# A four-block graph network: the recurrent candidate summed in PSUM, and a multi-head stage of one array strip per head

**Profiler page.** One profiled execution on the slowest core, in us unless ns is written; L12 is line 12 of the kernel. 1 busy time (PEld: TensorE's weight loads), 2 busy tenths in 40 slices (PEclk: granted clock), 3 DMA queues, 4 the chain that ended last, 5 costly groups with the idle time before them and its releaser, 6 DMA issues. The chain is left out here.

```text
span 1800.2 us, 31454 instructions
## 1 busy us (share of the span) xinstructions
PE 1633.8 (91%) x10634; PEld 1223.1 (68%) x10634; DVE 1448.3 (80%) x3408; ACT 1222.9 (68%) x2368; POOL 689.2 (38%) x873
## 2 busy tenths in 40 slices
PE   4898998989989898998989989899998989989896
PEld 2576776857667586776867768576675867768575
DVE  3698787887878888787887878878787887878875
ACT  2758667586776767668676675867768686675853
POOL 1243442425434243342524424253343534425243
PEclk8999999999999999999999999999999999999998
DMA  2001000010100101000010100101001010000000
GB/s 83 19 1 42 7 30 19 1 41 6 36 10 6 35 6 41 6 17 29 0 41 6 31 16 0 41 6 41 6 11 30 6 41 6 23 24 1 13 1 12
DMA packets 57646, 35.54 MB, mean 20 GB/s; under 512 B 2944, under 2 KB 53376, under 8 KB 57600
## 3 DMA queue, kind: packets, MB, share of 16 engines
q1 hardware_dynamic: 55728, 33.76, 6.3%
q10 hardware_dynamic: 1872, 1.19, 0.2%
HBM read 26.48 MB, written 8.45 MB: 19 GB/s over the span
## 5 line engine op out<-in xcount | busy, mean ns | idle before, releaser
L917 POOL TENSOR_TENSOR HTL<-HT,HTH 128x512 fp32r<-128x512 f32 x160 | 206.2, 1289 | 394.2 <-DVE HTH L1135 306.0
L923 POOL TENSOR_TENSOR XN<-XT,HT 128x512 f32<-128x512 f32 x160 | 222.3, 1389 | 120.8 <-ACT XT L766 120.8
L902 POOL TENSOR_TENSOR VE<-MV,EPSILON 128x4 f32<-128x4 f32 x128 | 35.0, 273 | 566.3 <-DVE MV L1012 566.3
L763 ACT ACTIVATE XT<-P,BRZ 128x512 f32<-128x512 f32 x160 | 110.4, 690 | 171.6 <-PE P L543 171.4
L503 PE MATMUL P<-HTH,WHHH 128*128 128x512 f32 x480 | 215.1, 448 | 0.0
L504 PE MATMUL P<-HTH,WHHL 128*128 128x512 f32 x480 | 189.3, 394 | 0.0
L1108 DVE SCALAR_TENSOR_TENSOR T<-P,BHH,XT 128x512 f32<-128x512 f32 x160 | 119.0, 744 | 79.1 <-ACT XT L763 79.1
L748 ACT ACTIVATE SC<-SC 128x512 f32<-128x512 f32 x256 | 146.7, 632 | 48.8 <-DVE SC L1062 48.1
L522 PEld LDWEIGHTS P<-A,H 128*128 128x128 f32 x1280 | 164.2, 191 | 15.4 <-ACT H L776 3.5
L1062 DVE TENSOR_TENSOR SC<-P,ADJT 128x512 f32<-128x512 f32 x256 | 162.8, 684 | 11.9 <-PE P L465 11.9
L522 PE MATMUL P<-A,H 128*128 128x128 f32 x1280 | 168.9, 275 | 0.0
(11 more groups left out here) (117 smaller groups left out, 4205.4 us busy)
## 6 DMA issues: line engine op xcount, KB each, us to landing
XIN<-in_x SPq DMA_DIRECT2D x32, 256.0 KB, 2.8
ADJ<-in_adj SPq DMA_DIRECT2D x32, 256.0 KB, 2.8
CAP<-cap_dram SPq DMA_DIRECT2D x32, 256.0 KB, 3.2
out<-OUT SPq DMA_DIRECT2D x32, 256.0 KB, 2.3
SC<-in_w2t ACTq DMA_DIRECT2D x1, 320.0 KB, 3.5
SC<-in_wiht ACTq DMA_DIRECT2D x1, 192.0 KB, 3.8
SC<-in_whht ACTq DMA_DIRECT2D x1, 192.0 KB, 4.9
W<-in_w ACTq DMA_DIRECT2D x2, 64.0 KB, 4.8
```

Source lines behind the costliest of these rows:

```text
L917: pool.tensor_tensor(S.HTL[:, :, :], S.HT[:, :, :], S.HTH[:, :, :].bitcast(F32), ALU.subtract).then_inc(S.s_htl, 1)
L923: pool.tensor_tensor(S.ZH[:, :, :], S.ZG[:, :, :], S.HT[:, :, :], ALU.mult)\
```

**Starting point.**

| measure | value |
|---|---|
| time, median of 3 runs | 1796.95 us (1794.92 to 1798.59) |
| span of the profiled execution | 1800.2 us |
| own time of the profiled execution | not recorded apart from its span |
| TensorE matmul, busy | 1633.8 us (91%) |
| TensorE weight load, busy | 1223.1 us (68%) |
| VectorE, busy | 1448.3 us (80%) |
| ScalarE, busy | 1222.9 us (68%) |
| GpSimd, busy | 689.2 us (38%) |
| mean granted clock of TensorE | 0.978 |

**Reference program.**

```python
def _L1(x, adj, W, b, C):                     # multi-head, H = 8, ATN = 16
    xt = einsum('bni,hio->bhno', x, W) + b[None, :, None, :]
    xC = einsum('bhno,hpo->bhnp', xt, C)
    scores = einsum('bhnp,bhmp->bhnm', xC, xt)
    alpha = tanh(scores * adj[:, None, :, :])
    heads = einsum('bhnm,bhmo->bhno', alpha, xt)
    return transpose(heads, (0, 2, 1, 3)).reshape(B, N, -1)

def gru_cell(m, h, w_ih, w_hh, b_ih, b_hh):   # after agg = A^T (h @ weight[l]), l = 0..4
    i_r, i_z, i_n = split(m @ w_ih.T + b_ih, 3)
    h_r, h_z, h_n = split(h @ w_hh.T + b_hh, 3)
    r, z = sigmoid(i_r + h_r), sigmoid(i_z + h_z)
    n = tanh(i_n + r * h_n)
    return (1.0 - z) * n + z * h
```

**Modification.** In the GRU layer VectorE writes the reset product back into the PSUM bank it was read from, and the three candidate products of the input share (formerly into another bank, right behind the gates) are accumulated onto it, in a stage of their own behind the other slot's aggregation; ScalarE's tanh reads the bank. The input addition and the 1-z pass go; the new state is z h - (z-1) n.

In the multi-head stage xC comes from the normed input by a product W C made once at the start, and the node-major features by a product with W instead of a transpose, their bias added by VectorE. ScalarE's second (rounded) copy of the features, the doubled YTH copies and the two copies of XN go; YTL is made once a tile. Scores are made one head at a time, 32 rows by 128 columns, and weighing and tanh each take two banks (1024 elements) in one instruction. The copy of a count ahead of each norm's means also goes.

```diff
@@ multi-head, TensorE
             def head_features_c(S, i, t):
-                pe.wait_ge(S.s_xh, TILES * i + t + 1)
-                pe.matmul(S.P[1 + t][:, :, :], C1[:, t, :], S.XT[:, t, :, :],
+                if t == 0:
+                    pe.wait_ge(S.s_hat, 2 * i + 2)
+                else:
+                    pe.wait_ge(S.s_x1, GROUP * (i + 1))
+                pe.matmul(S.P[0 if t else 3][:, :, :], W1C[:, t, :], S.HAT[:, :, :],
                           start=True, stop=True).then_inc(S.s_yt_ps, 1)
-            def turn_head_features(S, i):
...
-                        last = pe.transpose(bank[:, b, :], S.XT[:, t, b, :], IDENT[:, :])
...
+            def head_features_natural(S, i):
+                pe.wait_ge(S.s_xs, TILES * i + 1)
+                for b in range(GROUP):
+                    last = pe.matmul(S.P[1][:, b, :], S.HAT[:, b, :], W1R[:, :],
+                                     start=True, stop=True)
+                last.then_inc(S.s_xn_ps, 1)
...
-                for b in range(HALF):
+                for b in range(GROUP):
                     for y, start in ((S.YTH, True), (S.YTL, False)):
-                        for r in range(PAIR):
-                            rows = slice(PAD * PAIR * r, PAD * PAIR * (r + 1))
-                            last = pe.matmul(S.P[PAIR * t + r][:, PAIR * b:PAIR * b + PAIR, :],
-                                             S.XTS[rows, t, HALF * k + b, :],
-                                             y[rows, t, HALF * k + b, :, :],
-                                             start=start, stop=not start)
+                        for q in range(PAIR * j, PAIR * j + PAIR):
+                            rows = slice(PAD * q, PAD * q + PAD)
+                            last = pe.matmul(S.P[q][:, b, :], S.XTS[rows, t, b, :],
+                                             y[rows, t, b, :], start=start, stop=not start)
                 last.then_inc(S.s_sc_ps, 1)
@@ GRU, TensorE
-                pe.matmul(S.P[0][:, :, :], VH[:, l, 2, :], S.AGH[:, :, :], start=True, stop=False)
-                pe.matmul(S.P[0][:, :, :], VL[:, l, 2, :], S.AGH[:, :, :], start=False, stop=False)
-                pe.matmul(S.P[0][:, :, :], VH[:, l, 2, :], S.AGL[:, :, :], start=False, stop=True)\
-                    .then_inc(S.s_in_ps, 1)
+
+            def candidate(S, i, l):
+
+                pe.wait_ge(S.s_t, LAYERS * i + l + 1)
+                pe.matmul(S.P[1][:, :, :], VH[:, l, 2, :], S.AGH[:, :, :],
+                          start=False, stop=False, skip_group_check=True)
+                pe.matmul(S.P[1][:, :, :], VL[:, l, 2, :], S.AGH[:, :, :],
+                          start=False, stop=False, skip_group_check=True)
+                pe.matmul(S.P[1][:, :, :], VH[:, l, 2, :], S.AGL[:, :, :],
+                          start=False, stop=True, skip_group_check=True).then_inc(S.s_in_ps, 1)
...
                 at(turn_new, second, n - 1, 0)
                 at(gates_hidden, second, n - 1, 1)
                 at(aggregate, second, n - 1, 1)
+                at(candidate, first, n - 1, 1)
                 at(gates_low, second, n - 1, 1)
                 at(gates_input, second, n - 1, 1)
@@ ScalarE
             def features(S, i, t):
+
                 act.wait_ge(S.s_xt_ps, TILES * i + t + 1)
-                act.activation(S.XT[:, t, :, :], S.P[1 + t][:, :, :], ACT.Identity,
-                               bias=B1[:, t:t + 1]).then_inc(S.s_xt, 1)
-                act.activation(S.XTS[:, t, :, :], S.P[1 + t][:, :, :], ACT.Identity,
-                               bias=B1[:, t:t + 1]).then_inc(S.s_xh, 1)
+                act.activation(S.XTM[:, t, :, :].bitcast(F32R), S.P[1 + t][:, :, :], ACT.Identity,
+                               bias=B1L[:, t:t + 1], scale=LOWER[:, 0:1]).then_inc(S.s_xm, 1)
...
-                for p in range(PAIR):
-                    act.activation(S.YTH[:, t, :, p, :], S.P[1 + t][:, :, :], ACT.Identity,
-                                   scale=SHARE[:, p:p + 1]).then_inc(S.s_yt, 1)
-
-            def features_natural(S, i):
-                for t, bank in ((0, S.P[0]), (1, S.P[3])):
-                    act.wait_ge(S.s_xn_ps, TILES * i + t + 1)
-                    act.copy(S.XN[:, t, :, :], bank[:, :, :]).then_inc(S.s_xn, 1)
-
-            def alphas(S, i, k, q):
-                act.wait_ge(S.s_sc, QUADS * (2 * i + k) + q + 1)
-                act.activation(S.SC[:, q, :, :, :], S.SC[:, q, :, :, :], ACT.Tanh)\
+                act.activation(S.YTH[:, t, :, :], S.P[0 if t else 3][:, :, :], ACT.Identity,
+                               bias=BY[:, t:t + 1]).then_inc(S.s_yt, 1)
+
+            def alphas(S, i, t, j):
+                act.wait_ge(S.s_sc, QUADS * i + PAIR * t + j + 1)
+                two = slice(PAIR * j, PAIR * j + PAIR)
+                act.activation(S.SC[:, two, :, :], S.SC[:, two, :, :], ACT.Tanh)\
                     .then_inc(S.s_alpha, 1)
...
             def gate_n(S, i, l):
-                act.wait_ge(S.s_u, LAYERS * i + l + 1)
-                act.activation(S.NG[:, :, :], S.T[:, :, :], ACT.Tanh, bias=BIH[:, 2:3])\
+                act.wait_ge(S.s_in_ps, LAYERS * i + l + 1)
+                act.activation(S.NG[:, :, :], S.P[1][:, :, :], ACT.Tanh, bias=BIH[:, 2:3])\
                     .then_inc(S.s_ng, 1)
@@ VectorE
-                dve.tensor_copy(S.COUNT[:, norm, :], S.STAT[:, norm, :, 0]).then_inc(rows, 1)
+                dve.sem_inc(S.s_counted, 1)
...
+                two = slice(PAIR * j, PAIR * j + PAIR)
+                both = S.ADJT[:, :, :].unsqueeze(1).to_broadcast([128, PAIR, GROUP, 128])
+                dve.tensor_tensor(S.SC[:, two, :, :], S.PP[:, two, :, :], both, ALU.mult)\
+                    .then_inc(S.s_sc, 1)
...
-                for p in range(PAIR):
-                    dve.scalar_tensor_tensor(out=S.YTL[:, t, :, p, :], in0=S.P[1 + t][:, :, :],
-                                             scalar=SHARE[:, p:p + 1],
-                                             in1=S.YTH[:, t, :, p, :].bitcast(F32),
-                                             op0=ALU.mult, op1=ALU.subtract).then_inc(S.s_yl, 1)
+                dve.scalar_tensor_tensor(out=S.YTL[:, t, :, :], in0=S.P[0 if t else 3][:, :, :],
+                                         scalar=BY[:, t:t + 1], in1=S.YTH[:, t, :, :].bitcast(F32),
+                                         op0=ALU.add, op1=ALU.subtract).then_inc(S.s_yl, 1)
+
+            def features_natural(S, i):
+                dve.wait_ge(S.s_xn_ps, i + 1)
+                dve.tensor_tensor(S.XN[:, :, 0:HEADS * HEAD], S.P[1][:, :, :],
+                                  B1R[:, :].unsqueeze(1).to_broadcast([128, GROUP, HEADS * HEAD]),
+                                  ALU.add).then_inc(S.s_xn, 1)
...
-                dve.scalar_tensor_tensor(out=S.T[:, :, :], in0=S.P[1][:, :, :],
+                dve.scalar_tensor_tensor(out=S.P[1][:, :, :], in0=S.P[1][:, :, :],
                                          scalar=BHH[:, 2:3], in1=S.R[:, :, :],
                                          op0=ALU.add, op1=ALU.mult).then_inc(S.s_t, 1)
 
-            def one_minus_z(S, i, l):
-                dve.wait_ge(S.s_zg, LAYERS * i + l + 1)
-                dve.tensor_scalar(S.OMZ[:, :, :], S.ZG[:, :, :], -1.0, 1.0, ALU.mult, ALU.add)\
-                    .then_inc(S.s_omz, 1)
-
-            def n_input(S, i, l):
-
-                dve.wait_ge(S.s_t, LAYERS * i + l + 1)
-                dve.wait_ge(S.s_in_ps, LAYERS * i + l + 1)
-                dve.tensor_tensor(S.T[:, :, :], S.P[0][:, :, :], S.T[:, :, :], ALU.add)\
-                    .then_inc(S.s_u, 1)
-
             def n_share(S, i, l):
 
-                dve.wait_ge(S.s_omz, LAYERS * i + l + 1)
                 dve.wait_ge(S.s_ng, LAYERS * i + l + 1)
-                dve.tensor_tensor(S.Q[:, :, :], S.NG[:, :, :], S.OMZ[:, :, :], ALU.mult)\
+                dve.scalar_tensor_tensor(out=S.Q[:, :, :], in0=S.ZG[:, :, :], scalar=1.0,
+                                         in1=S.NG[:, :, :], op0=ALU.subtract, op1=ALU.mult)\
                     .then_inc(S.s_q, 1)
```

More of the change, by code:

```diff
@@ L71, in __init__ @@
         self.ADJT = tile("ADJT")
[L73 to L78, removed]
-        self.OT = sb(f"OT{n}", [128, TILES, GROUP, 128])
[L80 to L92, removed]
+        self.XTM = sb(f"XTM{n}", [128, TILES, GROUP, 128])
+        self.XTS = sb(f"XTS{n}", [128, TILES, GROUP, 128], F32R)
+        self.YTH = sb(f"YTH{n}", [128, TILES, GROUP, 128], F32R)
+        self.YTL = sb(f"YTL{n}", [128, TILES, GROUP, 128], F32R)
+        self.XN = sb(f"XN{n}", [128, GROUP, HEADS * HEAD + PAD - HEAD])
+        self.OT = sb(f"OT{n}", [128, TILES, GROUP, 128])
+        self.SC = sb(f"SC{n}", [128, QUADS, GROUP, 128])
+        self.ZRAW = self.SC[:, 0]
+        self.Z = self.SC[:, 1]
+        self.E = self.SC[:, 2]
+        self.ET = self.SC[:, 3]
+        self.R, self.ZG = self.XTM[:, 0], self.XTM[:, 1]
         self.NG, self.Q = self.OT[:, 0], self.OT[:, 1]
+        self.ZH = tile("ZH")
```

(135 more changed lines are left out.)

133 lines of the change are left out of this document (34 added, 99 removed).

**Effect.** The kernel now needs 6.9% more time.

The changed kernel takes 1921.76 us (median; 1916.82 to 1924.51), the kernel before 1796.43 us beside it: a ratio of 1.0695, 95% interval 1.0673 to 1.0718. It is slower by 125 us, 7.8 us in each of the 16 rounds.

What follows compares the result with a forecast made beforehand. The prediction took TensorE to bound the recurrent layers, ScalarE the multi-head stage and VectorE scoring. Terms of +1.5, -4 and zero gave -2.5 us a round, -40 us over 16 rounds: 1757 us, 1705 to 1808 in 8 of 10 cases.

Steps and rivals of the forecast that it cites:

- the loss of 0.15 us for each slot-layer: GRU layers: candidate products wait for VectorE's reset product, mostly covered; 0.15 us in each of ten slot-layers, +1.5 us a round.
- The strongest rival: GRU layers: TensorE stands for a whole VectorE pass, 0.69 us, per slot-layer; +46 us, 1843 us; slower had chance 0.20.
- 4 us a round from the multi-head stage: Stage before scoring, taken as ScalarE-bound: 7.9 us a round leaves ScalarE, half taken as gain, -4 us a round.
- the expected zero: Scoring, VectorE-bound: as many elements weighed in half the instructions, TensorE gets twice as many, shorter products; zero change.
- The GRU additions and 1-z passes: Recurrent layers: ten 1-z passes and ten input additions leaving VectorE each round lie off the TensorE-bound path.

**Why it was wrong.**

**The main cause of the measured outcome is the new order of TensorE's products in the GRU, made for a candidate that has to wait for the reset product (VectorE's r times the hidden share).** The three candidate products went behind the other slot's aggregation, and two sets of transposes of a new H went behind the other slot's gate products. With that order alone undone (candidate behind its own gates, transposes ahead, the input share added by VectorE again, all else as changed) the kernel took 1793.26 us instead of 1921.76. The products used to lie right behind a slot's gates and filled 0.7 us of TensorE there, while ScalarE's two sigmoids and the copy of H and VectorE's new H were made. Moved behind the other slot's aggregation, they leave that gap open, and they come late themselves: in the middle layers the tanh starts 2.15 us after the end of the reset product, where 0.76 us was the least with the products behind the gates. The two slots' layers no longer hide each other's chains: in the middle layers the time from one slot's r product to the other's (a slot-layer) is 5.5 us with the order undone and 6.0 to 6.4 us as changed. In the GRU part of a round, from the copy of HTH that opens it to the first slot's X3, TensorE has no product under way for 4.3 us; before and with the order undone it is at most 0.03 us.

**The step that failed: the loss of 0.15 us for each slot-layer, 1.5 us a round.** It was mis-sized: 7.7 us a round were measured. The forecast counted only the wait for the reset product, and there it was not far off: with that wait taken away and the place kept the kernel took 1906.35 us, 15 us less, 0.9 us a round. What it left out is that products which move also stop covering what they covered before, and that what depends on them comes later: the tanh, the new H and its transposes. TensorE busy 13.00 us of 13 was read as a bound by the number of its products, when it showed an order in which three products happened to lie just where two other engines needed 0.7 us.

**The strongest rival's price was right and its mechanism wrong.** It had TensorE standing for a whole pass of VectorE in each slot-layer, 6.9 us a round; the GRU lost 7.7. But of 149.6 us over the run in which TensorE's weight loads in the GRU waited for other engines, the reset product ended only 26.4. The time it gave, 1843 us, was too low mostly since it still counted 4 us a round back from the multi-head stage.

**The second step that failed: 4 us a round from the multi-head stage.** The forecast took half of what leaves ScalarE, 7.9 us a round. ScalarE, busy 5.00 us of 5 ahead of scoring, was relieved (over the run busy 1222.9 us before, 1104.6 us after). But with the granted clock at 1.00 (2.4 GHz) throughout, the time ahead of the scores, from the first slot's X3 on, fell only from 22.8 to 22.3 us: 0.5 us. The first scores then stand for VectorE's last results, the YTL passes and the bias addition to XN, 1.4 us a round (21.8 us over the run), where they stood 1.1 us for ScalarE's copy of XN before (16.8 us). ScalarE's relief became a wait for VectorE. In the mean over the rounds even the 0.5 us is gone, since the changed kernel had rounds with the clock at 1.2 GHz for longer, in which the rest of the round took 50.2 to 50.4 us instead of 47.3. Why those falls of the clock came wasn't tested.

**What held.** In scoring the expected zero held: from the first score to the last weighing it takes 18.65 us before and 18.64 us after, at a clock of 1.00. Weighing fell from 162.8 to 153.4 us busy, and VectorE's waits for the scores rose from 11.9 to 44.9 us, as each piece is twice as large. TensorE needs longer for the scores, 117.7 us busy over the run instead of 101.1.

The GRU additions and 1-z passes lay nearly off the path, as forecast. In a 13 us stretch of the GRU VectorE lost 4.1 us of its 11.75 us busy, and the GRU got no faster. With the order of TensorE undone and the 1-z passes gone, the GRU part took 59.5 us a round against 60.1 before. The additions were not removed apart from the move.

**My first explanation fell as well.** It said that one loop sets the layer: r product, two sigmoids, copy of H, aggregation, candidate, gates. Putting the copy of H ahead of the z sigmoid did shorten four middle slot-layers by 0.32 to 0.34 us as that loop asks, but the kernel took 1936.62 us, 15 us more, because in the last layers the next round's similarities stood for the z sigmoid. Putting the rounded aggregate ahead of the tanh left the GRU part at 67.8 us a round, with the waits passed to other producers. With the candidate moved ahead of the aggregation it took 1914.3 us, 8 us less, where 50 were expected. So several chains end within a few tenths of a microsecond of each other, and none alone is the bound.

What is shown is the sum, 128 us, by undoing: 8.2 us a round in the GRU part. Of these 8.2, 0.6 came back with the candidate ahead of the aggregation, and another 1.4 with the first slot's last candidate moved up too (1874.64 us). How the other 6.3 us divide stays open, between the uncovered gap, the later tanh and the transposes behind the other slot's gate products. These transposes are a rival for a part of it that wasn't tested apart: in the last layer they start 1.6 us after their input is ready, where it was 0.5 us before, 18 us more over 16 rounds.

**What to carry to other kernels.**

When products move in the order of a saturated in-order engine, price twice: what they now wait for, and what they had covered at the old place while other engines worked. A busy share of 100% says that the order fits, and not that it has slack. With two interleaved chains that each end just in time, relief of one producer shows up as a wait for the next, so settle the cause by undoing the whole move before tuning single waits. When an undoing moves two things, undo each alone as well. And before a difference of 10 us in 1900 is put down to an edit, compare stretches at the same granted clock: here the rest of a round took 47.3 us at 1.00 and 50.4 us at 0.90, with the same instructions.

**What the runs showed of the hardware.**

Writing the reset product to PSUM instead of SBUF cost VectorE 757 ns instead of 744, and the candidate's second and third products, accumulated on it, took 397 and 394 ns against 393 to 395 before: the sum in PSUM is nearly free by itself. One instruction over two banks saved little: weighing 1219 ns for 1024 elements against 2 x 684, tanh 1054 against 2 x 632. The Trainium skill's page "Advanced Engine Details and Errata", section "The Read-Write Bubble", advises large tiles of 512 or 1024 elements and one instruction over several banks, since latency shows between instructions; the trace agrees, at 0.15 and 0.21 us for each pair, and both were lost again to waits for larger pieces.

Halving the columns of a score product did not halve its time. Timeline of the changed kernel, products of 32 rows by 128 columns, two or four to a line:

```profile
992.38 0.27 PE L479 MATMUL P<-YTL,XTS 32*128 32x128 f32 x2
992.49 0.34 PE L479 MATMUL P<-YTH,XTS 32*128 32x128 f32 x4
...
992.82 0.34 PE L479 MATMUL P<-YTL,XTS 32*128 32x128 f32 x4
```

Within a batch of 16 products the pairs start 0.11 to 0.12 us apart, apart from the first; the pairs of 64 rows by 256 columns before started 0.12 to 0.22 us apart. A slot and round has 32 pairs where it had 16, but TensorE's busy time for the scores rose from 101.1 to 117.7 us over the run and not to twice as much. One reason is in the lines with four products: two batches there use different rows, and the second, which stands behind the first in the program, starts at 992.50 us, while the first one's last pair, which raises its semaphore, starts at 992.82. So for products on different rows of the array the recorded starts do not follow the program's order.
